# Macaron transformer kernel on 8 cores: the first layer norm's halves reordered, the first weight piece loaded and split in two, 56 dummy matmuls at the start

### What does this kernel compute?

```python
def _layernorm(x, axis=-1, eps=1e-05):
    m = jnp.mean(x, axis=axis, keepdims=True)
    v = jnp.var(x, axis=axis, keepdims=True)
    return (x - m) / jnp.sqrt(v + eps)

def _L0_ffn_ref(x, rW1, rb1, rW2, rb2, We1, be1, We2, be2):
    ...
    rh = jax.nn.gelu(x @ rW1 + rb1, approximate=False)
    router_logits = rh @ rW2 + rb2
    ...
    for e in range(E):                       # 4 experts, 128 -> 512 -> 128
        xi = x * token_mask[..., e:e + 1]
        h = jax.nn.gelu(xi @ We1[e] + be1[e], approximate=False)
        yo = h @ We2[e] + be2[e]
        out = out + yo * combine_w[..., e:e + 1]
    return out
...
    x = x + 0.5 * _L0_ffn_ref(_layernorm(x), ...)
    x = x + _L0_attn_ref(_layernorm(x), ...)
    x = x + 0.5 * _L0_ffn_ref(_layernorm(x), ...)
    x = x + 0.5 * _L1_ffn_ref(_layernorm(x), ...)
    x = x + _L1_attn_ref(_layernorm(x), ...)
    x = x + 0.5 * _L1_ffn_ref(_layernorm(x), ...)
```

### What does the change do?

- VectorE normalises the first half before it takes the statistics of the second. The weight's low part stands between the two, and the second half's normalisation now stands behind xTl of the first half.
- The first weight piece of 512 columns is loaded as two DMAs of 256 columns, rounded and split as two. The first two tiles of products need the first of them. The piece counters move up by one.
- 56 dummy matmuls run at the start, not 44.

```diff
--- before.py
+++ after.py
@@ -314,8 +314,10 @@
             if n >= HBANKS:
 
                 t.wait_ge(sig["g_done"], run * steps * PAIR + n - HBANKS + 1)
+            if run == 0 and n == PAIR:
+                t.wait_ge(w.split1, 2)
             if run == 0 and n % w.tiles_per_piece == 0:
-                t.wait_ge(w.split1, n // w.tiles_per_piece + 1)
+                t.wait_ge(w.split1, n // w.tiles_per_piece + 2)
             cols = slice(n * P, (n + 1) * P)
             product(t, m, H[n % HBANKS], w.w1h[:, cols], w.w1l[:, cols]).then_inc(sig["h_done"], 1)
 
@@ -1451,7 +1453,7 @@
 
 
 
-WARM_START = 44
+WARM_START = 56
 WARM = ((2, 0), (2, 2), (5, 14), (2, 2), (3, 10), (3, 6))
 WARM_OUTPUT, WARM_SCORES = (6, 6, 6), 8
 STAGES = (("ffn0", 0), ("att0", 0), ("ffn0", 1), ("ffn1", 0), ("att1", 0), ("ffn1", 1))
@@ -1589,7 +1591,7 @@
             s["steps"] = Count(s["vstep"])
         x_in, small_in, const = [sem(f"x_in{i}") for i in range(HALVES)], sem("small_in"), sem("const")
         router0_in, router1_in, qkvo_in, proj_in, angles_in = (sem(n) for n in ("router0_in", "router1_in", "qkvo_in", "proj_in", "angles_in"))
-        w1_in, w2_in = [sem(f"w1_in{i}") for i in range(4)], [sem(f"w2_in{i}") for i in range(4)]
+        loaded0 = [sem(f"piece_in{i}") for i in range(9)]
         raw1_in = [sem("L1_w1_in"), sem("L1_w2_in")]
         high0, w1_high, w2_high, router_high, qkvo_high, l1_small_high = (sem(n) for n in ("high0", "w1_high", "w2_high", "router_high", "qkvo_high", "l1_small_high"))
         stored, sel_made = sem("stored"), sem("sel_made")
@@ -1624,11 +1626,21 @@
                 return lambda j: (sigs[stage]["added"], j // HT + 1)
             return lambda j: (sigs[stage]["added"], run * CH + j + 1)
 
+        x0, x1, every = w["ffn0"], w["ffn1"], slice(None)
+
         def piece(i, name=None):
             return slice(i * PIECE, min((i + 1) * PIECE, weight[name].split) if name else (i + 1) * PIECE)
 
-        split0, loaded0 = {"L0_w1": w["ffn0"].split1, "L0_w2": w["ffn0"].split2}, {"L0_w1": w1_in, "L0_w2": w2_in}
-        pieces0 = [(f"L0_w{n}", i, split0[f"L0_w{n}"]) for n, i in ((1, 0), (1, 1), (2, 0), (1, 2), (2, 1), (1, 3), (2, 2), (2, 3))]
+        first_pair = [slice(i * PAIR * P, (i + 1) * PAIR * P) for i in range(2)]
+        pieces0 = [("L0_w1", first_pair[0], x0.split1), ("L0_w1", first_pair[1], x0.split1), ("L0_w1", piece(1), x0.split1), ("L0_w2", piece(0), x0.split2),
+                   ("L0_w1", piece(2), x0.split1), ("L0_w2", piece(1), x0.split2), ("L0_w1", piece(3), x0.split1), ("L0_w2", piece(2), x0.split2),
+                   ("L0_w2", piece(3, "L0_w2"), x0.split2)]
+
+        def load0(q, k):
+            name, cols, _ = pieces0[k]
+            if k == len(pieces0) - 1:
+                cols = piece(3)
+            q.dma_start(weight[name].raw[:, cols], A[name][:, cols]).then_inc(loaded0[k], 16)
 
         block = ctx.enter_context(nc.Block())
 
@@ -1638,10 +1650,9 @@
             for half in range(HALVES):
                 part = slice(half * HT, (half + 1) * HT)
                 sp.dma_start(m.X[:, part, :], xin[:, part, :]).then_inc(x_in[half], 16)
-            for name, i, _ in pieces0[1:]:
-                if (name, i) == ("L0_w1", 1):
-                    sp.dma_start(weight["L0_router"].raw[:, :], A["L0_router"]).then_inc(router0_in, 16)
-                sp.dma_start(weight[name].raw[:, piece(i)], A[name][:, piece(i)]).then_inc(loaded0[name][i], 16)
+            sp.dma_start(weight["L0_router"].raw[:, :], A["L0_router"]).then_inc(router0_in, 16)
+            for k in range(2, len(pieces0)):
+                load0(sp, k)
             for name, done in (("L0_qkvo", qkvo_in), ("L1_router", router1_in), ("L1_w1", raw1_in[0]), ("L1_w2", raw1_in[1]),
                                ("L1_proj", proj_in)):
                 sp.dma_start(weight[name].raw[:, :], A[name]).then_inc(done, 16)
@@ -1665,7 +1676,6 @@
             g.tensor_tensor(weight[name].low[:, part], weight[name].raw[:, part], f32(weight[name].high[:, part]), ALU.subtract).then_inc(done, 1)
 
 
-        x0, x1, every = w["ffn0"], w["ffn1"], slice(None)
 
         @block.tensor
         def _(t):
@@ -1685,13 +1695,13 @@
         def _(a):
             def first_high(step):
 
-                order = [(loaded0[name][i], name, piece(i, name), high0) for name, i, _ in pieces0]
+                order = [(loaded0[k], name, cols, high0) for k, (name, cols, _) in enumerate(pieces0)]
                 order = order[0:1] + [(router0_in, "L0_router", every, router_high)] + order[1:] + [(qkvo_in, "L0_qkvo", slice(0, 3 * D), qkvo_high)]
                 if step == -2:
-                    name, i, _ = pieces0[0]
-                    a.dma_start(weight[name].raw[:, piece(i)], A[name][:, piece(i)]).then_inc(loaded0[name][i], 16)
+                    load0(a, 0)
+                    load0(a, 1)
                     a.dma_start(small[:, :], A["small"]).then_inc(small_in, 16)
-                first = {-2: 0, -1: 1, 0: 3, 1: 4, 2: 6, 3: 6, 4: 7, 5: 8, 6: 9, 7: 10}
+                first = {-2: 0, -1: 1, 0: 4, 1: 5, 2: 7, 3: 7, 4: 8, 5: 9, 6: 10, 7: 11}
                 if step == 2:
                     a.activation(m.sel[:, :], part["sel"], ACT.Copy).then_inc(sel_made, 1)
                 if step + 1 in first:
@@ -1727,9 +1737,9 @@
         def _(v):
             def first_low(v):
                 low(v, router_high, 1, "L0_router", every, x0.router_split)
-                for n in (1, 2):
-                    name, i, done = pieces0[n]
-                    low(v, high0, n + 1, name, piece(i), done)
+                for n in (1, 2, 3):
+                    name, cols, done = pieces0[n]
+                    low(v, high0, n + 1, name, cols, done)
 
             def second_high(v):
 
@@ -1749,7 +1759,12 @@
                 stage, run = STAGES[k]
                 return NextNorm(v, m, sigs[stage], x_ready(k), run, xt_banks(m, stage))
 
-            after(0).finish(lambda part: None, beside=lambda: low(v, high0, 1, "L0_w1", piece(0), x0.split1))
+            def first_split(part):
+                if part == 1:
+                    name, cols, done = pieces0[0]
+                    low(v, high0, 1, name, cols, done)
+
+            after(0).finish(first_split, between=lambda: None)
             for k, (stage, run) in enumerate(STAGES):
                 if stage == "ffn0":
                     ffn0_vector(v, m, w[stage], sigs[stage], run, after(k + 1), first_low if k == 0 else None)
@@ -1764,9 +1779,9 @@
         def _(g):
             def first_low(s):
 
-                for n in {1: (3, 4), 3: (5,), 4: (6,), 5: (7,)}.get(s, ()):
-                    name, i, done = pieces0[n]
-                    low(g, high0, n + 1, name, piece(i, name), done)
+                for n in {1: (4, 5), 3: (6,), 4: (7,), 5: (8,)}.get(s, ()):
+                    name, cols, done = pieces0[n]
+                    low(g, high0, n + 1, name, cols, done)
                 if s == 6:
                     low(g, qkvo_high, 1, "L0_qkvo", slice(0, 3 * D), w["att0"].split)
```

### What does the profiler show before the change?

The page is one execution under the profiler, slowest core; times in us unless marked ns, Lnnn a source line. Parts: engine busy times, 40 slices in busy tenths (PEclk is TensorE's granted clock), DMA queues, the critical chain, the costliest instruction groups (busy, mean ns, idle before and its releaser), DMA issues.

```text
span 277.8 us, 3882 instructions; the slowest of 8 cores (271.7 to 277.8 us)
## 1 busy us (share of the span) xinstructions
PE 253.5 (91%) x1438; PEld 197.8 (71%) x1438; DVE 191.2 (69%) x375; ACT 175.3 (63%) x289; POOL 70.2 (25%) x82
## 2 busy tenths in 40 slices
PE   5399988897999799799998999999889999999995
PEld 5388776674766656687777788888675887888874
DVE  1438956569857552629757679879776774998892
ACT  2189962482765666699914898874415478977640
POOL 4106551029312229377521600000031210000000
PEclk9579999579999999999999999999999999999999
DMA  4999500000000000000000000000000000000001
GB/s 58 249 298 323 217 1 1 2 0 0 2 0 2 0 1 2 0 4 0 1 0 2 0 0 2 0 0 0 1 2 0 0 2 0 0 4 0 0 0 38
DMA packets 3554, 8.44 MB, mean 30 GB/s; under 512 B 592, under 2 KB 1872, under 8 KB 3280
## 3 DMA queue, kind: packets, MB, share of 16 engines
q1 hardware_dynamic: 3248, 7.87, 8.7%
q10 hardware_dynamic: 288, 0.32, 1.2%
HBM read 7.93 MB, written 0.26 MB: 30 GB/s over the span
## 4 chain that ended last, share of the span: by engine, by line
PE 61%; DVE 20%; issue 8%; ACT 4%; POOL 3%; DMA 3%; SPq 0%; DVEq 0%; ACTq 0%; POOLq 0%
PE psum L197 5%; PE psum L200 5%; PE psum L194 5%; PE psum L1010 5%; DVE ffn_gl L768 4%; PE psum L975 4%; PE psum L1032 3%; PE psum L527 3%; DMA X_s<-in_X 3%; PE psum L239 3%; PE psum L523 3%; PE psum L524 3%; PE psum L334 2%; DVE ln_stats L86 2%; DVE ffn_gl L704 2%
## 5 line engine op out<-in xcount | busy, mean ns | idle before, releaser
L574 ACT ACTIVATE ffn_g<-psum,small_s 128x512 f32<-128x512 f32 x64 | 40.8, 687 | 8.3 <-PE psum L200 6.1
L763 DVE TENSOR_TENSOR ffn_g<-ffn_g,psum 128x1024 f32<-128x1024 f32 x32 | 38.7, 1215 | 8.2 <-PE psum L239 7.9
L581 ACT ACTIVATE ffn_gh<-ffn_g 128x1024 fp32r<-128x1024 f32 x30 | 31.5, 1058 | 12.6 <-DVE ffn_g L763 12.5
L768 DVE TENSOR_TENSOR ffn_gl<-ffn_g,ffn_gh 128x1024 fp32r<-128x1024 f32 x30 | 36.5, 1218 | 4.1 <-ACT ffn_gh L581 4.1
L197 PE MATMUL psum<-xTh,kept_L_w_low 128*128 128x512 f32 x84 | 33.0, 393 | 0.0
L1173 DVE TENSOR_REDUCE neg_max<-psum 128x2 f32<-128x1024 f32 (+3 forms) x32 | 25.0, 818 | 8.9 <-PE psum L981 8.7
L1120 ACT ACTIVATE probs_pT<-psum 128x512 f32<-128x512 f32 (+1 forms) x48 | 23.0, 527 | 12.4 <-PE psum L1010 10.1
L153 POOL TENSOR_TENSOR ln_rstd<-ln_ve,neg_half 128x2 f32<-128x2 f32 x12 | 8.4, 700 | 76.2 <-DVE ln_ve L100 76.2
L523 PE MATMUL psum<-ffn_gh,high_L_w 128*128 128x512 f32 x60 | 23.7, 395 | 0.0
L524 PE MATMUL psum<-ffn_gh,kept_L_w_low 128*128 128x512 f32 x60 | 23.7, 395 | 0.0
L1665 POOL TENSOR_TENSOR kept_L_w_low<-kept_L_w_raw,high_L_w 128x512 fp32r<-128x512 f32 (+1 forms) x16 | 20.4, 1299 | 11.3 <-DVE ffn_gl L704 7.0
(11 more groups left out here) (223 smaller groups left out, 551.4 us busy)
## 6 DMA issues: line engine op xcount, KB each, us to landing
kept_L_w_raw<-in_L_w SPq DMA_DIRECT2D x2, 2048.0 KB, 16.5
kept_L_w_raw<-in_L_w SPq DMA_DIRECT2D x7, 256.0 KB, 8.8
cos_sin<-in_cos_sin SPq DMA_DIRECT2D x1, 512.0 KB, 18.5
kept_L_proj_raw<-in_L_proj SPq DMA_DIRECT2D x1, 320.0 KB, 18.5
X_s<-in_X SPq DMA_DIRECT2D x2, 128.0 KB, 5.3
kept_L_w_raw<-in_L_w ACTq DMA_DIRECT2D x1, 256.0 KB, 8.1
kept_L_qkvo_raw<-in_L_qkvo SPq DMA_DIRECT2D x1, 256.0 KB, 9.5
out<-X_s SPq DMA_DIRECT2D x2, 128.0 KB, 1.8
```

Source lines behind the costliest of these rows:

```text
L574: a.activation(m.g[e % G_RING][:, k, :], H[n % HBANKS], ACT.Gelu, bias=w.b1[:, n:n + 1]).then_inc(sig["g_done"], 1)
L581: a.activation(m.gh[e % RING][:, :, :], m.g[e % G_RING][:, :, :], ACT.Copy).then_inc(sig["gh"], 1)
L763: v.tensor_tensor(g, g, row.rearrange("p (o s) -> p o s", o=1).to_broadcast([P, PAIR, S]), ALU.mult).then_inc(sig["scaled"], 1)
L768: v.tensor_tensor(m.gl[e % G_RING][:, :, :], m.g[e % G_RING][:, :, :], f32(m.gh[e % RING][:, :, :]), ALU.subtract).then_inc(sig["gl"], 1)
```

### How fast was the old version?

| | before |
|---|---|
| time, median of 3 runs | 279.26 us (278.95 to 291.0) |
| profiled execution: its own time | 279.56 us |
| profiled execution: span of its slowest core (core 6) | 277.8 us |
| spans of the 8 cores | 271.7 to 277.8 us |
| TensorE busy, on core 6 | 253.5 us (91%) |
| VectorE busy | 191.2 us (69%) |
| ScalarE busy | 175.3 us (63%) |
| GpSimd busy | 70.2 us (25%) |

### What was expected?

The start was taken to wait for data, then the first norm's chain. About 0.45 us from scalings and transposes about 1.9 us earlier put the GELU near 13.9 us, not 15.78; 1.6 us likeliest, forecast 277.5 us, range 276.0 to 279.0.

### Faster or slower?

New time over old: 0.9935, so faster.

| | before | after |
|---|---|---|
| time, median of 20 runs each | 279.29 us | 277.42 us |
| ratio, 95% interval | | 0.9935 [0.9906, 0.9964] |
| profiled execution: its own time | 279.56 us | 276.92 us |
| its slowest core | core 6, 277.8 us | core 4, 275.1 us |
| spans of its 8 cores | 271.7 to 277.8 us, mean 274.6 | 269.8 to 275.1 us, mean 272.0 |

A forecast was written before the change was run, and what follows sets the result against it.

The forecast's parts named there:

- TensorE's order: Slowest core's first norm: second transposes, behind a product awaiting the weight's low part, start about 1.9 us earlier; the larger part.
- The early normalisation of the first half: VectorE, first norm: running it before 9.13 us takes 0.60 us of scalings from the second half's chain, about 0.45 on it.
- The statistics that wait for the weights: VectorE, second half: if weights still come late, statistics wait about 0.9 us for rounding and subtraction; half the gain is lost.
- The added instructions: Cut weight piece: one more rounding and one more subtraction, about 0.15 us each, hidden or nearly so.
- The end of the dummies: TensorE at the start: the twelve added dummies end near 6.5 us, before any real product can start.
- The rival: TensorE at the start: earlier, more broken work keeps half clock 4 us longer, losing 2 us or more; near 280.0 us.
- Carried to the end: Behind the first GELU: ScalarE and VectorE nearly always busy, so an earlier start moves everything; 1.6 us carried to the end.

### Why the prediction of 277.5 us was right, and which of its steps was not

The forecast was a gain of 1.6 to 1.8 us out of the start, and 0.65%, 1.8 us, came. The number was right; the reason given for most of it was not the main one. That the two agree is in part luck: the forecast took its gain from VectorE's and TensorE's order, which by itself saved no time that could be measured, and put at nothing the earlier arrivals that the split brought, which came with most of the gain.

**Main cause, as measured.** The split of the first weight piece: loaded, rounded and subtracted as two. With the split alone, in the old order and with 44 dummies, the kernel took 0.9957 [0.9921, 0.9992] of the time before, and the mean core span (over the cores of all timed executions) fell from 274.3 to 272.9 us, 1.5 of the 2.2 us that the whole change gives. It acts twice. The first 256 columns can be rounded from 6.66 us on, as a mean over the cores, where the 512 came at 7.74. And the input's second half, whose own DMA is unchanged, lands 4.7 us after its issue instead of 6.4, so its statistics begin at 6.02 instead of 7.71 us. The second effect was shown by itself: with only the load cut and the rounding waiting for both parts, the input landed after 4.94 us (cut by columns) and 3.60 us (cut by partitions). Over all kernels run, each in one profiled execution, the whole piece gave means of 5.8 to 6.5 us (four kernels) and the cut one 3.6 to 5.05 (six). Without the split in the computation only part of that arrives: with the load cut by columns the weights, both parts together, came at 8.49 us and the first GELU at 13.60, against 12.31 with the full split and 14.34 before.

**The step that failed: what the order is worth.** The prediction put the gain down to TensorE's order: the second half's transposes stood behind a product that waited for the weight's low part, and with that low part made earlier they would start 1.9 us earlier. The mechanism is real. With the order alone the stretch from the second statistics to the first GELU shrank from 6.63 to 4.85 us. But the same order puts the second statistics behind the weights on VectorE, and with the whole piece they began at 9.04 us, not 7.71. The kernel with the order alone took 1.0002 [0.9960, 1.0044] of the time before. The prediction saw this debt (0.9 us, should the weights come late) but took the arrivals of before as given, both the weights' and the input's. It is the split that moves them, and so makes the order pay: put on top of split and dummies it took the mean core span from 272.75 to 272.17 us and the GELU from 12.12 to 11.54. That difference of the spans, 0.6 us, has an uncertainty of 0.4. In the new order it is the weights that count, not the input: with the whole piece the second statistics began at 9.04 us, in the changed kernel at 7.16. Of these 1.88 us, 1.40 are the earlier weights and 0.48 the rounding and the subtraction of half as many columns.

**The early normalisation of the first half**, put at 0.45 us, measured 0.44 us of that stretch when it was moved alone (6.63 to 6.19).

**The statistics that wait for the weights** were named by the prediction as the way to lose half of the gain. This happened, on all 8 cores of the changed kernel and not only on the slowest: on none of them did the second statistics wait for the input. They started at 7.16 us on the mean, though the input was there about 0.8 us before, so the debt was near the 0.9 us that the prediction feared. It did not eat up half of the gain, because it counts from an input that landed earlier: with the weights 1.37 us earlier than before, the statistics still began 0.55 us earlier than before.

**The added instructions** cost about what was said (0.15 us each): rounding 256 columns took 0.42 us (0.63 for 512) and subtracting 0.43 (0.69), so 0.2 us more for each pair, hidden ahead of the GELU.

**The end of the dummies** was missed. The prediction had the twelve added ones end near 6.5 us, before any real work of TensorE. They ended at 6.7 us on the mean, 7.55 at the latest, and on all 8 cores the first half's transposes, whose input was normalised by 5.8 us on the mean, began only when the dummies ran out. On seven cores this was hidden behind the second half's power on GpSimd; on core 6 it held back the second normalisation by about 0.2 us.

**The clock.** The rival was TensorE held longer at half clock, with 280.0 us. The reverse came: the slowest core was granted 0.78 and 0.80 in 8 to 12 and 12 to 16 us, where it had been 0.50 in both. The 12 added dummies raise the clock. In 8 to 12 us the changed kernel was granted 0.95 on the mean of its cores, and 0.69 with 44 dummies; without the new order it was 0.91 with 56 and 0.62 with 44; in the kernel before 0.65 with its 44, and 0.78 with 56. With 44 dummies in the changed kernel the GELU came 0.4 us later. In time the dummies couldn't be told from nothing: alone they measured 0.9984 [0.9953, 1.0015]. Nor is the clock the main cause: the split alone, at 0.62 up to its first GELU, kept 1.5 us of the gain. The Trainium skill, in "TensorE: Matmul & The Clock Gate", section "Part 1: The HAM clock gate", says that the gate on the clock follows how busy the engine has been; the rows here agree as far as a busier engine (3.49 instead of 1.42 us of 4 to 8 us) was followed by the higher clock. Busy time in that stretch alone does not decide it: two cores of the changed kernel with 44 dummies were busy for 3.44 us of it and were granted 0.76 and 0.82 in the next 4 us, where two cores of the changed kernel with 3.43 us were granted 1.00.

**Carried to the end.** The prediction let the earlier GELU move everything behind it, because ScalarE and VectorE are nearly always busy from there. The step held, though its reason is true of the first microseconds only: on core 6 of the kernel before ScalarE was busy for 15.8 of the 16 us up to 32 us, but over the whole span for 63% and VectorE for 69%, while TensorE was busy for 91%. From the first GELU to a core's end both kernels took the same, 260.2 and 260.4 us on the mean. The GELU moved by 2.8 us in the profiled executions and the mean core span by 2.2 us over many. The time, which is that of the slowest of 8 cores, fell by 1.8 us.

**What stays open.** Why a cut transfer on one queue lets another queue's through. The Trainium skill, in "DMA: Bandwidth & Descriptors", section "Queues, rings and completion order", says that each DMA engine takes turns between queues and drains a whole packet of descriptors before it switches. That would fit: the weight piece lies on ScalarE's queue and the input on SyncE's, and a whole piece is a longer turn. The traces agree in direction (input 5.8 to 6.5 us beside one DMA of 256 KB, 3.6 to 5.05 us beside two of 128 KB), but no run here shows the turns themselves, nor why a cut by partitions does more than one by columns (one execution of each). Nor was one other difference taken apart: in every kernel with the cut load the next load on ScalarE's queue, 61 KB of small tensors, was issued later too, at 2.35 us or more in place of 1.88.

### What carries over to other kernels?

At a kernel's start look at which transfer the first dependent work waits for, and try to cut a large one that runs beside it. Here the input landed 1.7 us earlier beside two halves of the weight piece than beside the whole, and the small first piece let the computation begin. Cut the computation along with the load: the two halves together came 0.75 us later than the whole had. An engine's program order turns every wait into a wait of all that stands behind it; moving work forward pays only when its own data come before those of the work that it now precedes, so check the order and the arrivals together. When the time is that of the slowest of several cores, split a small gain by the start times read on all cores and by the mean span of the cores over many executions, as here the maximum alone was too noisy to assign half a per cent to one of three edits.

### What did the runs show of the hardware that was not expected?

Whether 256 KB on the other queue went as one transfer or as two moved the landing of the input, by up to 2.8 us of 6.4 (whole, and cut by partitions), with the input's own DMAs untouched.

And a late start makes up only part of what sets the slowest core apart. The granted clock in 40 slices of the span, for cores 4 and 0 of the same execution of the changed kernel:

```profile
PEclk9799999597999999999999999999999999999999
```

```profile
PEclk9999999999999999999999999999999999999999
```

Core 4 took 275.1 us and core 0 269.9. Their first GELUs lie 1.78 us apart (12.74 and 10.96); the rest, 3.4 us, lies behind it (262.4 against 258.9 us), in a core whose clock fell again in the slices at 48 to 55 and 62 to 69 us. In the changed kernel the cores whose clock was 0.994 or more over the whole span made up 0.48 of all and took 270.7 us on the mean; those below 0.978 took 275.3. Before, the first group was 0.11 of the cores.

The rest of the time goes with these later falls of the clock, whatever the kernel. Ten kernels were profiled. On 35 of their cores the granted clock stayed at 9 tenths or more in every slice behind the fourth, and these took 258.4 to 259.1 us from the first GELU to the end. On 43 it fell there again (two cores at a lower clock throughout are left out), and these took 260.0 to 263.4 us. No edit was seen to choose the one or the other: 4 cores of the kernel before and 3 of the changed one were in the first group.
